# Mamba-style scan, cross-attention and experts on one core: the first batch's x, projection and dt apart from the second's, and the softplus of its first 128 channels by itself

**Profiler page.** One profiled execution on the slowest core, in us unless ns is written; L12 is line 12 of the kernel. 1 busy time (PEld: TensorE's weight loads), 2 busy tenths in 40 slices (PEclk: granted clock), 3 DMA queues, 4 the chain that ended last, 5 costly groups with the idle time before them and its releaser, 6 DMA issues.

```text
span 869.1 us, 15527 instructions
## 1 busy us (share of the span) xinstructions
PE 750.3 (86%) x5528; PEld 464.4 (53%) x5528; DVE 625.2 (72%) x950; ACT 460.6 (53%) x982; POOL 403.3 (46%) x347
## 2 busy tenths in 40 slices
PE   5058478877889989999999989999999999789995
PEld 2025244444444556666666656676666766554442
DVE  5867887889653388769777776697786877557666
ACT  4743355544434377748566565575575775422221
POOL 2955597777432153425423441354144346046871
PEclk7568798998999999999999999999999999999998
DMA  6700023000020458869769686698597796902211
GB/s 228 315 0 1 0 74 121 1 0 1 1 98 0 146 98 153 178 109 186 149 110 191 126 148 126 125 165 169 92 188 144 143 170 116 208 29 98 97 48 48
DMA packets 221105, 95.54 MB, mean 110 GB/s; under 512 B 204704, under 2 KB 204768, under 8 KB 220144
## 3 DMA queue, kind: packets, MB, share of 16 engines
q1 hardware_dynamic: 219088, 94.46, 49.4%
q10 hardware_dynamic: 1952, 0.19, 0.2%
HBM read 43.18 MB, written 1.11 MB: 51 GB/s over the span
## 4 chain that ended last, share of the span: by engine, by line
PE 51%; DVE 24%; issue 11%; ACT 6%; POOL 5%; DMA 1%; DVEq 0%; SPq 0%; ACTq 0%; POOLq 0%
PE SR L1333 8%; PE PG L1192 8%; PE PO L1231 6%; DVE mx L904 6%; PE PO L1051 5%; DVE SR L790 5%; PE PG L1168 4%; PE SR L1207 4%; PE PG L1051 4%; PE SR L1051 3%; PE SR L1210 2%; DVE RA L884 2%; DVE RB L884 2%; PE PG L1178 2%; POOL RB L357 1%
## 5 line engine op out<-in xcount | busy, mean ns | idle before, releaser
L654 ACT ACTIVATE RB<-SR,negb,cq 128x768 f32<-128x768 f32 x128 | 126.8, 990 | 132.8 <-DVE negb L911 131.1
L429 POOL TENSOR_TENSOR cq<-ssq,half 128x4 f32<-128x4 f32 x32 | 32.4, 1014 | 266.8 <-DVE ssq L878 266.8
L375 POOL TENSOR_TENSOR RB<-RB 128x512 f16<-128x512 f32 x96 | 128.9, 1343 | 8.0
L904 DVE TENSOR_REDUCE mx<-SR 128x1 f32<-128x768 f32 x128 | 121.4, 949 | 4.9 <-PE SR L1210 4.9
L1231 PE MATMUL PO<-RA,RB 128*128 128x128 f16 x768 | 106.4, 220 | 0.0
L1207 PE MATMUL SR<-kTc_hi,RA 128*128 (+1 forms) x256 | 98.2, 383 | 4.7 <-issue 3.9
L1231 PE MATMUL PO<-RA,Vc_hi 128*128 128x128 f16 x1024 | 93.2, 220 | 5.8 <-DVE RA L889 2.8
L357 POOL TENSOR_TENSOR RB<-RB,Vc_lo 128x1024 f32<-128x1024 f32 x32 | 76.8, 2401 | 25.3 <-PE SR L1071 23.7
L373 POOL TENSOR_SCALAR RB<-RB 128x512 f16<-128x512 f32 x96 | 76.2, 793 | 22.1 <-PE SR L1333 14.0
L1333 PE MATMUL SR<-RB 128*128 128x512 f16 x384 | 83.5, 379 | 2.8 <-DVE RB L817 1.7
L1231 PEld LDWEIGHTS PO<-RA,Vc_hi 128*128 (+1 forms) x1024 | 74.0, 101 | 21.3 <-issue 3.3
(11 more groups left out here) (171 smaller groups left out, 1355.2 us busy)
## 6 DMA issues: line engine op xcount, KB each, us to landing
RB<-wa SPq DMA_DIRECT2D x48, 256.0 KB, 4.3
RB<-wb SPq DMA_DIRECT2D x48, 256.0 KB, 4.0
RB<-scratch SPq DMA_DIRECT2D x16, 512.0 KB, 6.0
kTc_hi<-pieces SPq DMA_DIRECT2D x2, 1024.0 KB, 5.9
kTc_lo<-pieces SPq DMA_DIRECT2D x2, 1024.0 KB, 13.5
RA<-be SPq DMA_DIRECT2D x1, 2048.0 KB, 7.9
RB<-xT SPq DMA_DIRECT2D x4, 256.0 KB, 3.8
Vc_hi<-pieces SPq DMA_DIRECT2D x1, 1024.0 KB, 18.0
```

The lines of the kernel that those rows point to most:

```text
L375: last = pool.tensor_tensor(w[1][:, c, :], f[:, c, :], w[0][:, c, :], ALU.subtract)
L654: act.activation(Pb[s % RING], ring(ph + s)[0], ACT.Exp, scale=cq[:, h, t:t + 1], bias=negb[:, s:s + 1], accum_out=lsum[:, s:s + 1]).then_ ...
L904: dve.reduce_max(mx[:, s:s + 1], ring(ph + s)[0], AX.X).then_inc(S["mx_done"], 1)
```

**Timings so far.**

- time, median of 3 runs (lowest to highest): 869.72 us (869.5 to 874.16)
- profiled execution: its time, its span: 870.91 us, 869.1 us
- busy share of TensorE, VectorE, ScalarE, GpSimd: 86%, 72%, 53%, 46%
- mean granted TensorE clock, of full speed: 0.939
- chain that ended last: TensorE, VectorE, issue, ScalarE, GpSimd: 51%, 24%, 11%, 6%, 5%
- VectorE busy in the first five 40ths of the span, in tenths: 5 8 6 7 8
- granted TensorE clock in the same five, in tenths: 7 5 6 8 7
- first x projection matmul, first scan, first context matmul: 3.87, 25.50, 44.84 us
- transfers in the first 75 us: 11.82 MB, mean 158 GB/s; busy until about 39 us

**Computes.**

```python
xp = jnp.einsum('bld,rd->blr', x, x_proj_w)             # x: 2 batches, 256 tokens, 512 channels
dt_in, B, C = xp[..., :16], xp[..., 16:32], xp[..., 32:]
dt = jax.nn.softplus(jnp.einsum('blr,dr->bld', dt_in, dt_proj_w) + dt_proj_b)
dA = jnp.exp(dt[..., None] * A)                         # A = -exp(A_log), 512 x 16
dBx = dt[..., None] * B[:, :, None, :] * x[..., None]
h = dA_t * h + dBx_t                                    # scan over the 256 tokens
y_t = jnp.einsum('bdn,bn->bd', h, C_t)
x = layernorm(x + y + D * x)
x = layernorm(x + cross_attention(x, ctx_4096))         # k, v of 1024 context tokens and of x
x = layernorm(x + experts(x))                           # top 2 of 8
```

**Modification.** x is loaded as three transfers: two for the first batch's halves of channels, one for the second batch. The projection, its copy and the product for dt are done for the first batch and then for the second (`xp`, `xp_evac`, `dt_in`), and each batch's B and C go to HBM once its own copy is made (before, both behind the one copy). The softplus goes in three parts (`PARTS`): the first 256 columns (block 0 of the first batch), its other 768, and the second batch's 1024. The middle part's `sp_error` and `sp_sum` stand between the first scan and `splits(1)` on VectorE; its ScalarE passes stand ahead of `exps(0, 0)`. `splits(0)` now follows the first part's softplus. Five of the eight small loads are issued from SyncE's queue in place of ScalarE's, and only the other three are waited for by the product for dt. Groups 1 to 3 are issued later among the loads of B and C. The product for dt of the first batch goes to other PSUM banks.

```diff
+PARTS = ((0, 0, 1), (0, 1, HC), (1, 0, HC))
...
-        dtp = [[PS[0][:, c * SX:(c + 1) * SX] for c in range(HC)],
+        dtp = [[PG[:, 0:SX], PO[:, 0:SX], PO[:, SX:2 * SX], PS[1][:, 0:SX]],
...
-        N_SMALL = 8
+        N_SMALL = 5
+
+        def dt_part(j):
+
+            return 1 if j == 0 else 2 if j < HC else 3
...
+            for k, (c0, c1, b) in enumerate(((0, 2, 0), (2, 4, 0), (0, 4, 1))):
+                sp.dma_start(xT_s[:, c0:c1, b * SX:(b + 1) * SX],
+                             xT[c0 * P:c1 * P, b * SX:(b + 1) * SX].rearrange("(c p) t -> p c t", p=P)).then_inc(x_ld[k], 16)
...
+            small = [(dsk_s[:, :], dskip), (qkw[:, :], qnw), (knw_s[:, :], knw),
+                     (wg_s[:, :, :], wg.rearrange("(c p) e -> p c e", p=P)), (bg_s[:, :], bg.partition_broadcast(P))]
+            assert len(small) == N_SMALL
+            for dst, src in small:
+                sp.dma_start(dst, src).then_inc(S["ld_small"], 16)
+
+            def bc_out(b):
+                sp.wait_ge(S["xp_sb"], b + 1)
                 sp.dma_start(scratch[b], xp_s[DTR:DTR + 2 * NS, b * SX:(b + 1) * SX]).then_inc(S["bc_out"], 16)
-            group(1)
-            sp.wait_ge(S["bc_out"], 32)
+
+            bc_out(0)
+            sp.wait_ge(S["bc_out"], 16)
             b_chunk(0, 0)
             c_chunk(0, 0)
+            bc_out(1)
             b_chunk(0, 1)
+            c_chunk(0, 1)
+            group(1)
+            b_chunk(0, 2)
             group(2)
-            c_chunk(0, 1)
-            b_chunk(0, 2)
             c_chunk(0, 2)
-            group(3)
             b_chunk(0, 3)
             c_chunk(0, 3)
+            group(3)
+            sp.wait_ge(S["bc_out"], 32)
             group(4)
             group(5)
...
-                pool.wait_ge(S["dt_ready"], b + 1)
+                pool.wait_ge(S["dt_ready"], dt_part(j))
+                if j == 0:
+                    pool.wait_ge(S["xp_mm"], 2)
...
             act.dma_start(wx_s, wx.rearrange("(c p) r -> p c r", p=P)).then_inc(S["ld_wx"], 16)
-            small = [(wdt_s[0:DTR, :], wdt), (dtb_s[:, :], dtb),
-                     (A_s[:, :], alog), (dsk_s[:, :], dskip), (qkw[:, :], qnw), (knw_s[:, :], knw),
-                     (wg_s[:, :, :], wg.rearrange("(c p) e -> p c e", p=P)), (bg_s[:, :], bg.partition_broadcast(P))]
-            assert len(small) == N_SMALL
-            for dst, src in small:
-                act.dma_start(dst, src).then_inc(S["ld_small"], 16)
+            for dst, src in ((wdt_s[0:DTR, :], wdt), (dtb_s[:, :], dtb), (A_s[:, :], alog)):
+                act.dma_start(dst, src).then_inc(S["ld_dt"], 16)
             act.preload_act_table_set("natural_log_exp_and_others")
-            act.wait_ge(S["xp_mm"], 1)
-            act.activation(xp_s[0:48, :], PS[1][0:48, 512:1024], ACT.Copy).then_inc(S["xp_sb"], 1)
-            act.wait_ge(S["ld_small"], 16 * N_SMALL)
-            act.activation(A_s[:, :], A_s[:, :], ACT.Exp).then_inc(S["A_exp"], 1)
-
-            def sp_abs(b):
-                act.wait_ge(S["dtl_mm"], HC * (b + 1))
-                for c in range(HC):
+
+            def xp_evac(b):
+                act.wait_ge(S["xp_mm"], b + 1)
+                act.activation(xp_s[0:48, b * SX:(b + 1) * SX], PS[1][0:48, 512:512 + SX], ACT.Copy).then_inc(S["xp_sb"], 1)
+
+            def sp_abs(k):
+                b, c0, c1 = PARTS[k]
+                for c in range(c0, c1):
+                    act.wait_ge(S["dtl_mm"], HC * b + (c | 1) + 1 if b else (1, 3, 3, 4)[c])
                     act.activation(sp_e[b][:, c * SX:(c + 1) * SX], dtp[b][c], ACT.Abs, bias=dtb_s[:, c:c + 1])\
                         .then_inc(S["sp_abs"], 1)
...
+            def sp_logs(k):
+                b, c0, c1 = PARTS[k]
+                e, l, r = (v[b][:, c0 * SX:c1 * SX] for v in (sp_e, sp_l, sp_r))
+                act.wait_ge(S["sp_abs"], HC * b + c1)
...
+            xp_evac(0)
+            act.wait_ge(S["ld_dt"], 48)
+            act.activation(A_s[:, :], A_s[:, :], ACT.Exp).then_inc(S["A_exp"], 1)
             sp_abs(0)
             sp_logs(0)
+            xp_evac(1)
             sp_abs(1)
-            for c in range(HC):
-                act.activation(dt_s[:, HC + c, :], dtp[1][c], ACT.Relu, bias=dtb_s[:, c:c + 1]).then_inc(S["sp_max"], 1)
+            sp_logs(1)
             act.wait_ge(S["A_ready"], 1)
             act.wait_ge(S["zc_ready"], 1)
 
             def exps(j, c):
...
-                act.wait_ge(S["dt_ready"], j // HC + 1)
+                act.wait_ge(S["dt_ready"], dt_part(j))
+                if j == 0 and c == 1:
+                    act.wait_ge(S["sp_max"], HC)
...
-            act.wait_ge(S["qkw_ready"], 2)
             exps(0, 0)
             exps(0, 1)
+            sp_abs(2)
+            for c in range(HC):
+                act.activation(dt_s[:, HC + c, :], dtp[1][c], ACT.Relu, bias=dtb_s[:, c:c + 1]).then_inc(S["sp_max"], 1)
+            act.wait_ge(S["qkw_ready"], 2)
+            act.wait_ge(S["bc_out"], 32)
             split_high(1)
-            sp_logs(1)
+            sp_logs(2)
             split_high(2)
...
+            dve.wait_ge(S["A_exp"], 1)
+            dve.tensor_scalar(A_s[:, :], A_s[:, :], -1.0, None, ALU.mult).then_inc(S["A_ready"], 1)
...
+            def sp_error(k):
+
+                b, c0, c1 = PARTS[k]
+                u, e = (v[b][:, c0 * SX:c1 * SX] for v in (sp_u, sp_e))
...
+            sp_positive(0)
+            sp_error(0)
+            sp_sum(0)
+            sp_positive(1)
+            splits(0)
             dve.wait_ge(S["ld_small"], 16 * N_SMALL)
             dve.tensor_tensor(qkw[:, :], qkw[:, :], knw_s[:, :], ALU.mult).then_inc(S["qkw_ready"], 1)
             dve.tensor_scalar(dsk_s[:, :], dsk_s[:, :], 1.0, None, ALU.add).then_inc(S["qkw_ready"], 1)
...
                 scan(j, 0)
                 if j == 0:
+                    sp_error(1)
+                    sp_sum(1)
                     splits(1)
...
-                    sp_error(1)
+                    sp_error(2)
...
-                    sp_sum(1)
+                    sp_sum(2)
...
-            for c in range(HC):
-                pe.wait_ge(x_ld[c], 16)
-                last = pe.matmul(PS[1][0:48, 512:1024], wx_s[:, c, :], xT_s[:, c, :], start=(c == 0), stop=(c == HC - 1))
-            last.then_inc(S["xp_mm"], 1)
-            pe.wait_ge(S["xp_sb"], 1)
-            pe.wait_ge(S["ld_small"], 16 * N_SMALL)
-            for b in range(NB):
+
+            def xp(b):
+                for c in range(HC):
+                    if b:
+                        pe.wait_ge(x_ld[2], 16)
+                    elif c % 2 == 0:
+                        pe.wait_ge(x_ld[c // 2], 16)
+                    last = pe.matmul(PS[1][0:48, 512:512 + SX], wx_s[:, c, :], xT_s[:, c, b * SX:(b + 1) * SX],
+                                     start=(c == 0), stop=(c == HC - 1))
+                last.then_inc(S["xp_mm"], 1)
+
+            def dt_in(b):
+                pe.wait_ge(S["xp_sb"], b + 1)
                 for c in range(HC):
                     pe.matmul(dtp[b][c], wdt_s[0:DTR, c * P:(c + 1) * P], xp_s[0:DTR, b * SX:(b + 1) * SX],
                               start=True, stop=True).then_inc(S["dtl_mm"], 1)
+
+            xp(0)
+            pe.wait_ge(S["ld_dt"], 48)
+            dt_in(0)
+            xp(1)
+            dt_in(1)
+            pe.wait_ge(S["ld_small"], 16 * N_SMALL)
```

More of the change, by code:

```diff
@@ L189, in decoder_layer @@
         S = {n: sem(n) for n in (
-            "ld_wx", "ld_small", "ld_be", "const_ready", "xp_mm", "xp_sb", "bc_out", "dtl_mm", "sp_abs",
+            "ld_wx", "ld_dt", "ld_small", "ld_be", "const_ready", "xp_mm", "xp_sb", "bc_out", "dtl_mm", "sp_abs",
             "sp_exp", "sp_ln", "sp_diff", "sp_max", "sp_inv", "sp_v", "A_exp", "A_ready", "qkw_ready", "split_v", "split_p", "dt_ready",
@@ L200, in decoder_layer @@
             "o_dma", "pool_waited")}
-        x_ld = [sem(f"x_ld{c}") for c in range(HC)]
+        x_ld = [sem(f"x_ld{k}") for k in range(3)]
         pt_ld = [sem(f"pt_ld{r}") for r in range(RING)]
@@ L210, in _ @@
         def _(sp):
-            for c in range(HC):
-                sp.dma_start(xT_s[:, c, :], xT[c * P:(c + 1) * P, :]).then_inc(x_ld[c], 16)
+            for k, (c0, c1, b) in enumerate(((0, 2, 0), (2, 4, 0), (0, 4, 1))):
+                sp.dma_start(xT_s[:, c0:c1, b * SX:(b + 1) * SX],
+                             xT[c0 * P:c1 * P, b * SX:(b + 1) * SX].rearrange("(c p) t -> p c t", p=P)).then_inc(x_ld[k], 16)
             def group(g):
@@ L225, in _ @@
             group(0)
-            sp.wait_ge(S["xp_sb"], 1)
-            for b in range(NB):
+            small = [(dsk_s[:, :], dskip), (qkw[:, :], qnw), (knw_s[:, :], knw),
[5 more added lines that the diff above has]
+                sp.wait_ge(S["xp_sb"], b + 1)
                 sp.dma_start(scratch[b], xp_s[DTR:DTR + 2 * NS, b * SX:(b + 1) * SX]).then_inc(S["bc_out"], 16)
-            group(1)
-            sp.wait_ge(S["bc_out"], 32)
+            bc_out(0)
```

(54 more changed lines are left out.)

**Effect.** Run time went up by 0.73%.

The changed kernel takes 875.33 us (median of 9 runs, 873.47 to 880.15), the kernel before 869.27 us beside it (9 runs). The ratio is 1.0073, with a 95% interval of 1.0046 to 1.0099: slower by about 6 us. The profiled execution of the changed kernel took 878.7 us (span 876.5 us), so it is one of its longer ones.

A forecast was written before the change was run, and what follows sets the result against it. The prediction took the way to dt, then VectorE, as the bound where the change acts. With the context matmul 2.7 us earlier, 869.7 - 2.7 = 867.0 us, in 8 of 10 cases between 863.0 and 871.5.

The forecast's parts named there:

- What bounds the kernel, and that a shift of the first context matmul is kept: Where the change acts: first the way to dt, then VectorE bounds; an earlier first context matmul is kept to the end.
- The first scan at 20.5 us, 5 us earlier: On VectorE, the first scan starts at 20.5 us in place of 25.50, with dt's product ending near 14.5 us.
- The 3.33 us of idle time on VectorE that were to be saved: VectorE's idle wait for GpSimd before the first scan, 3.33 us, remains as the gain, less some fixed instruction cost.
- The middle part's five passes, each about 0.9 us, 4.5 us: On VectorE between first scan and second split, five softplus passes give back 4.5 us of the earlier scan.
- The context matmul some 2.7 us earlier: The first context matmul on TensorE starts about 42 us, some 2.7 us earlier, making the time 867.0 us.
- Perhaps a shorter second split: VectorE's second split may shorten: two subtractions took 4.27 us there beside a busy GpSimd, 3.21 us in the third.
- The other side named in the prediction: Middle-part passes stretch beside GpSimd's dBx, or groups land late: matmul at 47 us, end 872; slower by over 0.5%: 0.10.
- groups landing too late: Second and third groups land too late for the splits: the other way to matmul at 47 us and end at 872.

The follow-up runs named there:

- the first experiments: Four edits of the changed kernel: four middle-part passes left out, 868.59 us; GpSimd held back, 874.13; first split ahead, 874.49; softplus whole, first split behind it, 873.6.

**Why the prediction was wrong.**

The prediction put the first context matmul 2.7 us earlier and the time at 867.0 us; the matmul came 4.57 us later, at 49.41 us, and the time was 875.33 us against 869.27. The main cause of the slower kernel: the change puts three quarters of VectorE's part of the first batch's softplus behind the first scan, into a stretch where GpSimd works on SBUF too, and there the two hold each other up. Before, that part of the softplus ran while GpSimd sat idle for 9 us, waiting for dt:

```profile
22.25 0.72 POOL L345 TENSOR_TENSOR Vc_lo<-RB 128x256 f32<-128x256 f32 x1 [9.00 <-DVE RB L753]
```

In the change the five passes of 768 columns behind the first scan took 8.1 us, and GpSimd's two subtractions beside them 3.42 us (2.28 in the kernel before); with GpSimd held back over just that stretch the five passes took 4.4 us. So 4.4 us of moved work and 3.7 us of stretch came between the first two scans. With GpSimd held back the time was 874.13 us, an interval that overlaps that of the change, so the stretch by itself is shown in the trace and not in the time. With four of the five passes left out, the first context matmul came 5.2 us earlier and the kernel took 868.59 us, a ratio of 0.9965 to the kernel before. With the softplus and the first split (VectorE's share of turning the first 1 MB group into fp16 pairs) back in their old places, but the new front (x, projection and dt by batch) and the later loads kept, it took 867.7 us, a ratio of 0.997. The kernel before with nothing but the softplus in three parts took 872.03 us, a ratio of 1.0038, with the same three long passes.

The Trainium skill's page "SBUF — State Buffer", in its sections "SBUF: two separate sides" and "Who interferes with whom", states that a VectorE instruction with two SBUF inputs contends with a GpSimd instruction that reads SBUF, and that the pair of ports they share is an exclusive lock, held for the whole instruction. The traces agree: a product of one column, two SBUF inputs, took 2.30 us beside a dBx and 0.15 us where GpSimd was idle, while the scan, which takes one input from PSUM, took 2.28 to 2.30 us beside GpSimd or not.

Point by point:

- What bounds the kernel, and that a shift of the first context matmul is kept: right. The matmul came 4.57 us late and the lag was 4.9 us at the start of attention. The 6 us of the medians hold that lag, as their interval is 4.0 to 8.6 us; the profiled execution took more than the median, 878.7 us, and had a lower TensorE clock near the end of attention (last section).
- "The first scan at 20.5 us, 5 us earlier": this step failed. It came 1.57 us earlier, at 23.93, so 3.4 us later than forecast. Some 1.9 us of that arose ahead of VectorE: the second projection ended at 16.3 us and not 14.5, since the first began 0.38 us later than before, the two took 3.56 and 3.65 us and not 3.2 each, and the product for dt began 2.16 us behind the first, when the load of A_log had landed at 9.92 us, and not 1.5. The rest arose on VectorE: idle for 2.7 us until 17.87 us, it then had the Relu passes, the first split and the one-column product, stretched to 2.30 us, to do before the scan. With the first split moved ahead of the Relu passes the scan started at 22.35 us; in the kernel before with nothing but the parts of the softplus it started at 20.94 us. The 3.33 us of idle time on VectorE that were to be saved became 2.7 us in another place.
- "The middle part's five passes, each about 0.9 us, 4.5 us": this step failed too, by 3.6 us. The passes are 4.4 us long by themselves, so the size was right for an idle GpSimd; beside a busy one they took 8.1. The hint stood in the profile of before, where two subtractions took 4.27 and 3.21 us beside GpSimd, and one took 0.69 us where GpSimd was idle. The prediction used it only for the second split and for the other side.
- "The context matmul some 2.7 us earlier": this sum does not follow from its own terms. A first scan 5 us earlier, less 4.5 us given back, leaves 0.5 us and whatever a shorter second split adds; the 2.7 us were taken from the idle time of 3.33 us instead, of which those terms save only that 0.5 us.
- "Perhaps a shorter second split": right, 3.19 us in place of 4.27; the last stretch to the matmul was 0.91 us shorter as well. Neither makes up for the rest.
- The other side named in the prediction (the passes stretch, matmul at 47 us, 872 us) was the mechanism that came; a kernel slower by over 0.5% had a chance of 0.10. Its size was too small, 49.41 us and 875.33, as the late first scan came on top. Its second half, groups landing too late, was not seen: GpSimd's 4.43 us of idle ahead of the second split were a wait for ScalarE's part, VectorE was busy for all but 0.17 us between the first two scans, and the kernel with the same loads and the old order of VectorE's work was faster than before.

What each part is worth, by ratios to the kernel before: the parts of the softplus alone 1.0038, the front with softplus and split in their old order 0.997, all together 1.0073. The two do not add up. The front's gain was a shorter way from the first to the second scan, 4.92 us in place of 7.67, as VectorE's second split was all but done when GpSimd's part of it began; with the softplus's middle part between those scans that way is 14.72 us with the new front and 14.73 us without it. And the first scan, at 20.94 us with the parts alone, comes at 23.93 us with the front and the split behind the softplus. The share of the split's place (1.0048 with it ahead of the Relu passes) is not resolved by the intervals, only by its trace: 2.3 us at the matmul.

**What to carry to other kernels.**

Cutting a wait pays only if the work that is moved out of it finds as good a place. Before moving VectorE passes, look at which engine was idle beside them: their lengths from a stretch with an idle GpSimd do not hold in one with a busy GpSimd, and the same line's rows elsewhere in the trace show by how much. Where both must use SBUF, lay GpSimd's work beside VectorE's work on PSUM, such as the scan here, which took 2.3 us either way.

**What was unexpected of the hardware.**

A tiny instruction can cost as much as a large one: the product of one column took 2.30 us behind a dBx, and 0.15 us where GpSimd was idle.

A gain can be lost again where TensorE's granted clock is lower. With GpSimd held back until the softplus's middle part was done, the second sum over the states started at 66.58 us, 0.3 us earlier than before, but the third at 86.48 us against 84.40, and the transpose that ends the scan's steps at 246.4 us against 241.2. The 20 us from the second sum, first with GpSimd held back, then in the kernel before:

```profile
66.60:86.60 20.00, 17.84 (x72) 9.76 (x73) 13.70 (x12) 7.65 (x25) 9.16 (x5) 0.76 0.00 1
```

```profile
66.90:86.90 20.00, 17.43 (x88) 10.89 (x88) 14.69 (x13) 8.53 (x32) 10.18 (x5) 0.90 0.00 1
```

The granted clock (third figure from the end) is 0.76 against 0.90 of full speed, a mix of the levels 1.2 and 2.4 GHz, and fewer matmuls fit in. Up to the third sum 2.4 us were lost; what the rest of the loss is due to is not shown. Ahead of it TensorE had been busy 10.16 of 20.79 us with GpSimd held back, and 11.45 of 22.06 in the kernel before. Likewise the profiled execution of the change had 0.77 from 760.50 to 768.00 us, behind 7.5 us with TensorE busy for 4.77, and took 6.23 us for 21 matmuls. The kernel before, busy for 4.77 of the 7 us ahead, took 4.55 us for them at 1.00. These are single executions, and the kernel before has longer ones at a lower clock too: of its 31 executions beside the first experiments, the seven with a mean granted clock of 0.932 to 0.934 took 874.3 to 876.3 us, the other 24 (0.936 to 0.945) 868.3 to 872.5. Whether a later start makes such dips likelier is open, and so is how much of the difference between a matmul's shift and the medians they make up.
